# The decay factors of a retention layer off its rotary tables, x centred on VectorE, 92 idle matmuls for 78, and a new order of steps

### What is the reference?

```python
x = x + retention(_layernorm(x))
x = x + ffn(_layernorm(x))

# retention
q, k, v = (proj(Wq), proj(Wk), proj(Wv))             # 16 heads of 8
q, k = _apply_rope(q, cos, sin), _apply_rope(k, cos, sin)
qk = jnp.einsum('bhtd,bhsd->bhts', q, k) * (1.0 / np.sqrt(DH))
qk = qk * decay[None]                                 # gamma_h ** (n - m), 0 above the diagonal
out = jnp.einsum('bhts,bhsd->bhtd', qk, v)
mu = jnp.mean(out, axis=-1, keepdims=True)            # over the 8 of a head
var = jnp.mean((out - mu) ** 2, axis=-1, keepdims=True)
out = (out - mu) * jax.lax.rsqrt(var + EPS)
out = out * gn_weight + gn_bias
return out @ Wo.T

# ffn
h = _rms(x, n1_w)
q, k, v = _rms(heads(wq), qn_w), _rms(heads(wk), kn_w), heads(wv)
attn = softmax(where(causal, q k^T * HD ** -0.5, -inf))
x = x + (attn v) @ wo.T                               # first 32 channels of the sum set to 0
xf = _rms(x, n2_w)
wts = top-2 of softmax(xf @ gate_w.T), divided by their sum
moe = wts[0] * o0(xf) + wts[1] * o1(xf) + wts[2] * o2(xf) + wts[3] * o3(xf)   # 2 to 4 layers each, gelu or silu
return x + moe                                        # first 32 channels of moe set to 0
```

### Which lines change?

The rotary tables are read as they are loaded, by broadcast; the steps `TB` and their tile `turn` are gone. The decay of the key goes onto the values in a new pass of GpSimd behind `V1`; the decay of the query is dropped, and the epsilon of the head norm is scaled in its place, so that the norm's root on ScalarE now takes the variance that VectorE writes and no longer the bare sum. x is centred on VectorE with its mean before `XT`, for which the step `W1` (a matmul, a copy on ScalarE) is gone. The first `LN` and `XT` go in three groups of tiles (1, 1, 2) and no longer in two (2, 2). The final sum of the residuals on GpSimd gets a step of its own, `BS`. The matmuls on zeros are 92: 24 ahead of the second `XT`, 60 from the retention's third output to the attention, 8 at the end; and all steps stand in a new order.

```diff
-LEAD = ((0, 2), (2, 2))
+LEAD = ((0, 1), (1, 1), (2, 2))
...
-WM 4 14, MK, WM 4 1, CV, WM 4 6, LN 0, LN 1, WM 4 10, XT 0, W1, XT 1, Q1 0, TB 0, TB 1, RP 0, TB 2, Q1 1, Q1 2, QT 0, V1 0, KT 0
-W2, RP 1, TB 3, RP 2, V1 1, ST 0, KT 1, QT 1, SC 0 0 + SC 0 1, Q1 3, RP 3, SC 1 0 + SC 1 1, RO 0, WM 4 5, V1 2, CM, QT 2, N1 0
-GV 0, GR 0, GN 0, RO 1, KT 2, ST 1, N1 1, GV 1, ON 0, ST 2, KT 3, GR 1, WO1 0, V1 3, CS, X1 0, WT 0, GN 1, SC 2 0 + SC 2 1
...
-RT 2, OUT 0, U0 2, DA 3, U3 2, L3 1, DA 2, L3 2, DB 1, DB 2, WM 4 7, OUT 1, WM 4 2, OUT 2, WM 4 3
...
+WM 4 2, CV, MK, WM 16 0, LN 0, LN 1, XT 0, WM 4 12, XT 1, LN 2, CM, Q1 0, RP 0, Q1 1, RP 1, XT 2, V1 0, KT 0, Q1 2, QT 0, RP 2
+V1 1, KT 1, V1 2, QT 1, SC 0 0 + SC 0 1, SC 1 0 + SC 1 1, Q1 3, RO 0, W2, RP 3, ST 0, N1 0, GV 0, V1 3, GR 0, KT 2, KT 3, GN 0
+RO 1, ST 1, ON 0, QT 2, N1 1, ST 2, GV 1, GR 1, WO1 0, X1 0, WT 0, SC 2 0 + SC 2 1, SC 3 0 + SC 3 1, Q2 0, HV 0, HR 0, GN 1
+RO 2, RO 3, ON 1, WQ 0, RM 0, HI 1 0, LO 1 0, HI 0 0, LO 0 0, WM 4 10, CS, N1 2, WM 4 18, WO1 1, S2 1 0, GV 2, WT 1, GR 2
+S2 0 0, WM 4 1, X1 1, Q2 1, WQ 1, GN 2, MX 0 0 1, ON 2, HV 1, HR 1, MX 0 0 0, WO1 2, X1 2, WT 2, MX 0 1 0, RM 1, Q2 2, Q2 3
+HV 2, HI 0 1, LO 0 1, WM 4 16, HI 1 1, LO 1 1, MX 0 1 1, MT 0 0, SH 0 0, WM 4 4, HR 2, WM 4 15, WQ 2, S2 0 1, S2 1 1, WM 4 8
+RM 2, HI 1 2, EX 0 0 0 1 + EX 0 0 0 0, LO 1 2, WM 4 5, HI 0 2, MX 1 0 1, MT 0 1, MX 1 0 0, S2 1 2, SH 0 1, LO 0 2, WM 4 13
...
+MX 1 1 0 + MX 1 1 1, S2 0 2, S2 0 3, S2 1 3, MX 2 0 0 1, WM 4 6, Z 0, Z 1, MT 1 0, MX 3 0 0 1 + EX 0 1 0 1, WM 4 19, MT 1 1
+SH 1 0, MX 3 1 1 1, SH 1 1, WM 4 7, EX 0 1 0 0, MX 3 0 1 1 + EX 1 0 0 0, WM 4 9, MX 3 0 1 0 + EX 1 1 0 0
+MX 3 0 0 0 + EX 1 0 0 1, WM 4 11, MX 3 1 0 1 + MX 3 1 1 0, WM 4 14, MT 3 0, SH 3 0, EX 1 1 0 1, MX 3 1 0 0, PV 1 0 0
+MX 2 1 0 1 + EX 3 0 0 1, PV 1 1 0, OT 1, MT 3 1, MX 2 0 0 0, SH 3 1, EX 3 0 1 1 + EX 3 0 0 0, MX 2 0 1 1, PV 0 0 0, MX 2 0 1 0
...
+U3 1, DA 0, DA 1, G 2, U 2, GX 1, U0 1, DB 0, OUT 0, U0 2, H1 2, RT 1, L2 2, DA 3, DA 2, L3 2, DB 1, DB 2, WM 4 3, WM 4 17
+OUT 1, OUT 2
...
-        "decay": np.concatenate([dq, dk], 1).astype(f), "cos": by_token(cos), "sin": by_token(sin),
+        "decay": np.concatenate([dk, EPS_LN * D * dk * dk], 1).astype(f), "cos": by_token(cos), "sin": by_token(sin),
...
-            def centred(k, source, done):
-
-                def run():
-                    await_(done, 1)
-                    await_(loaded[source], 16)
-                    product((f"W{k}",), [mean[:, k - 1, :]], w[f"qkv{k}"], 3 * C)
-                return run
+            def centred():
+
+                await_(scaled_made, 1)
+                await_(loaded["third"], 16)
+                product(("W2",), [mean[:, 1, :]], w["qkv2"], 3 * C)
 
             def xt(h):
                 await_(ident_made, 1)
-                await_(x_loaded[h], 16)
-                transposed(("XT", h), [x_in[:, t, :] for t in chunk(h, LEAD)])
+                await_(S["x_centred"], NTH["LN", h])
+                transposed(("XT", h), [z[:, t, :] for t in chunk(h, LEAD)])
 
             def q1(t):
-                await_(w1_ready, 1)
+                await_(loaded["first"], 16)
...
             def st(t):
 
-                await_(S["v1_ready"], NTH["V1", t])
+                await_(S["v1_scaled"], NTH["V1", t])
...
             def group_root(h):
-                act.wait_ge(S["group_sum"], h + 1)
+                act.wait_ge(S["group_var"], h + 1)
+                at = part(MID, h)
+                A_(flat(group_l[:, at]), flat(group_v[:, at]), ACT.Ln).then_inc(S["group_log"], 1)
+                act.wait_ge(S["group_log"], h + 1)
+                A_(flat(group_y[:, at]), flat(group_l[:, at]), ACT.Exp, scale=-0.5).then_inc(S["group_root"], 1)
...
             def ln(h):
-                dve.wait_ge(x_loaded[h], 16)
+                dve.wait_ge(x_loaded[LEAD[h][0] // PT], 16)
                 moments(x_in, 0, chunk(h, LEAD))
+                for t in chunk(h, LEAD):
+                    last = V.tensor_scalar(z[:, t, :], x_in[:, t, :], mv[:, 0, t, 0:1], None, ALU.subtract)
+                last.then_inc(S["x_centred"], 1)
...
             def rotate(t):
 
-                dve.wait_ge(S[f"turn_ready{t // PT}"], NTH["TB", t])
                 dve.wait_ge(S["lead_root"], NTH["LN", index(LEAD, t)])
                 src, r = source(("Q1", t)), lead_y[:, t:t + 1]
-                parts = lambda ap, k: ap.rearrange("p (h d) -> p h d", d=D)[:, :, D // 2 * k:D // 2 * k + D // 2]
+                whole = lambda ap: ap.rearrange("p (h d) -> p h d", d=D)
+                side = lambda k: slice(D // 2 * k, D // 2 * k + D // 2)
+                factor = lambda name: w[name][:, D * t:D * t + D].unsqueeze(1).broadcast_to([128, 2 * H, D])
                 for k in range(2):
-                    V.scalar_tensor_tensor(parts(sq[:, t, :], k), parts(src[:, 0:2 * C], 1 - k), r, parts(turn[:, t, 1, :], k), ALU.mult, ALU.mult)
-                V.scalar_tensor_tensor(raw[:, t, :], src[:, 0:2 * C], r, turn[:, t, 0, :], ALU.mult, ALU.mult).then_inc(S["rope_read"], 1)
+                    V.scalar_tensor_tensor(whole(sq[:, t, :])[:, :, side(k)], whole(src[:, 0:2 * C])[:, :, side(1 - k)], r, factor("sin")[:, :, side(k)],
+                                           ALU.mult, ALU.mult)
+                V.scalar_tensor_tensor(whole(raw[:, t, :]), whole(src[:, 0:2 * C]), r, factor("cos"), ALU.mult, ALU.mult).then_inc(S["rope_read"], 1)
...
-                V.tensor_scalar(group_v[:, at], group_s[:, at], 1.0 / D, EPS_LN, ALU.mult, ALU.add).then_inc(S["group_var"], 1)
+                V.scalar_tensor_tensor(group_v[:, at], group_s[:, at], 1.0 / D, w["decay"][:, H:2 * H].unsqueeze(1).broadcast_to([128, MID[h][1], H]),
+                                       ALU.mult, ALU.add).then_inc(S["group_var"], 1)
...
-            def rope_table(t):
-
-                if t >= PT:
-                    return
-                dve.wait_ge(x_loaded[0], 16)
-                for k, name in enumerate(("cos", "sin")):
-                    last = V.tensor_tensor(turn[:, t, k, :].rearrange("p (h d) -> p h d", d=D), bc(w["decay"], D),
-                                           w[name][:, D * t:D * t + D].unsqueeze(1).broadcast_to([128, 2 * H, D]), ALU.mult)
-                last.then_inc(S["turn_ready0"], 1)
-
...
-                    dve.wait_ge(S["base_ready"], NTH["Y", c])
+                    dve.wait_ge(S["base_ready"], NTH["BS", c])
...
+            def scaled_values(t):
+
+                if t == 0:
+                    pool.wait_ge(x_loaded[0], 16)
+                pool.wait_ge(S["v1_ready"], NTH["V1", t])
+                rows = values(v1x, t, SHIFT)
+                Q.tensor_tensor(rows, rows, bc(w["decay"][:, 0:H], D), ALU.mult).then_inc(S["v1_scaled"], 1)
...
-                        "Y": residuals})
+                        "BS": residuals})
```

More of the change, by code:

```diff
@@ L69 @@
 TABLE = """
-WM 4 14, MK, WM 4 1, CV, WM 4 6, LN 0, LN 1, WM 4 10, XT 0, W1, XT 1, Q1 0, TB 0, TB 1, RP 0, TB 2, Q1 1, Q1 2, QT 0, V1 0, KT 0
-W2, RP 1, TB 3, RP 2, V1 1, ST 0, KT 1, QT 1, SC 0 0 + SC 0 1, Q1 3, RP 3, SC 1 0 + SC 1 1, RO 0, WM 4 5, V1 2, CM, QT 2, N1 0
-GV 0, GR 0, GN 0, RO 1, KT 2, ST 1, N1 1, GV 1, ON 0, ST 2, KT 3, GR 1, WO1 0, V1 3, CS, X1 0, WT 0, GN 1, SC 2 0 + SC 2 1
-SC 3 0 + SC 3 1, Q2 0, HV 0, HR 0, WM 4 12, ON 1, WQ 0, RM 0, RO 2, RO 3, WO1 1, HI 1 0, WT 1, HI 0 0, X1 1, LO 1 0, N1 2, Q2 1
@@ L74 @@
[L74 to L83, removed]
@@ L84 @@
-U0 0, OT 2, GX 0, WO2 1, Y 1, T2 1, N2 2, L2 0, D3 0, T3 1, AO 2, G 0, WO2 2, XF 1, Y 2, T2 2, T3 2, L3 0, G 1, XF 2, U0 1, U3 0
-H1 0, GT 1, L1 1, L1 2, GX 1, G 2, RT 0, D3 1, DA 0, DA 1, U3 1, D3 2, RT 1, DB 0, L2 1, U 1, H1 1, U 2, H1 2, GT 2, L2 2, GX 2
-RT 2, OUT 0, U0 2, DA 3, U3 2, L3 1, DA 2, L3 2, DB 1, DB 2, WM 4 7, OUT 1, WM 4 2, OUT 2, WM 4 3
+WM 4 2, CV, MK, WM 16 0, LN 0, LN 1, XT 0, WM 4 12, XT 1, LN 2, CM, Q1 0, RP 0, Q1 1, RP 1, XT 2, V1 0, KT 0, Q1 2, QT 0, RP 2
+V1 1, KT 1, V1 2, QT 1, SC 0 0 + SC 0 1, SC 1 0 + SC 1 1, Q1 3, RO 0, W2, RP 3, ST 0, N1 0, GV 0, V1 3, GR 0, KT 2, KT 3, GN 0
@@ new lines @@
+MX 1 1 0 + MX 1 1 1, S2 0 2, S2 0 3, S2 1 3, MX 2 0 0 1, WM 4 6, Z 0, Z 1, MT 1 0, MX 3 0 0 1 + EX 0 1 0 1, WM 4 19, MT 1 1
+SH 1 0, MX 3 1 1 1, SH 1 1, WM 4 7, EX 0 1 0 0, MX 3 0 1 1 + EX 1 0 0 0, WM 4 9, MX 3 0 1 0 + EX 1 1 0 0
+MX 3 0 0 0 + EX 1 0 0 1, WM 4 11, MX 3 1 0 1 + MX 3 1 1 0, WM 4 14, MT 3 0, SH 3 0, EX 1 1 0 1, MX 3 1 0 0, PV 1 0 0
+MX 2 1 0 1 + EX 3 0 0 1, PV 1 1 0, OT 1, MT 3 1, MX 2 0 0 0, SH 3 1, EX 3 0 1 1 + EX 3 0 0 0, MX 2 0 1 1, PV 0 0 0, MX 2 0 1 0
+PV 0 1 0, OT 0, EX 3 0 1 0, N2 1, MX 2 1 1 1 + EX 3 1 1 0, EX 3 1 1 1, Z 2, N2 0, MX 2 1 0 0, PV 3 0 0, AO 0, MT 2 0, SH 2 0
@@ new lines @@
+EX 3 1 0 1 + EX 3 1 0 0, MX 2 1 1 0, PV 3 0 1, WO2 0, Y 0, BS 0, MT 2 1, EX 2 0 1 0, SH 2 1, T2 0, EX 2 0 0 1, EX 2 0 0 0, T3 0
+EX 2 0 1 1, PV 3 1 0, PV 3 1 1, OT 3, EX 2 1 0 0 + EX 2 1 0 1, PV 2 0 0, PV 2 0 1, XF 0, N2 3, EX 2 1 1 1 + EX 2 1 1 0, PV 2 1 0
```

(50 more changed lines are left out.)

### What does the profiler show before the change?

How to read it: one execution, slowest core, us unless ns; L and a number is a source line. 1 busy time by engine, 2 the same in 40 slices (tenths; PEclk the granted TensorE clock), 3 DMA queues, 4 the chain that set the end, 5 groups by cost and what they waited for, 6 DMA issues and landing times.

```text
span 106.9 us, 3221 instructions; the slowest of 8 cores (106.2 to 106.9 us)
## 1 busy us (share of the span) xinstructions
PE 101.8 (95%) x1268; PEld 81.7 (76%) x1268; DVE 79.5 (74%) x257; ACT 66.7 (62%) x168; POOL 43.5 (41%) x94
## 2 busy tenths in 40 slices
PE   5996999999996999999999999999999999999996
PEld 4643767797884768677776778888888899999994
DVE  5599987779787899999999989562224276689481
ACT  5640848779688377856784688979794557123210
POOL 6987047328221072242396014384993142100300
DMA  2999100000000000000000000000000000001001
GB/s 29 259 291 316 81 6 0 3 6 0 9 0 0 0 0 5 6 2 2 5 0 8 0 8 2 0 6 8 0 0 0 0 6 0 0 0 55 0 0 49
DMA packets 1534, 3.10 MB, mean 29 GB/s; under 512 B 176, under 2 KB 1264, under 8 KB 1392
## 3 DMA queue, kind: packets, MB, share of 16 engines
q1 hardware_dynamic: 1376, 2.71, 9.0%
q10 hardware_dynamic: 144, 0.20, 0.6%
HBM read 2.61 MB, written 0.26 MB: 27 GB/s over the span
## 4 chain that ended last, share of the span: by engine, by line
PE 83%; DVE 10%; ACT 3%; issue 2%; DVEq 0%
PE bank L684 16%; PE bank L420 11%; PE bank L648 9%; PE bank L413 7%; PE bank L722 7%; PE bank L691 6%; PE bank L558 6%; PE bank L583 5%; PE bank L476 4%; PE bank L506 3%; DVE mneg L1032 3%; PE bank L546 2%; DVE qk L1019 1%; DVE heads_s L1001 1%; PE bank L529 1%
## 5 line engine op out<-in xcount | busy, mean ns | idle before, releaser
L1032 DVE TENSOR_REDUCE mneg<-bank 128x1 f32<-128x384 f32 (+3 forms) x48 | 25.5, 593 | 1.8 <-PE bank L558 1.7
L838 ACT ACTIVATE p<-bank 128x512 f32<-128x512 f32 (+1 forms) x48 | 21.3, 537 | 4.3 <-PE bank L583 4.2
L1172 POOL TENSOR_SCALAR_AFFINE_SELECT p<-p 128x256 f32<-128x256 f32 x32 | 12.7, 418 | 19.9 <-ACT p L838 19.2
L864 ACT ACTIVATE p<-bank 128x256 f32<-128x256 f32 (+2 forms) x21 | 8.7, 434 | 14.3 <-PE bank L684 14.1
L722 PE MATMUL bank<-zeros 128*128 128x256 bf16 x78 | 12.2, 303 | 1.1 <-DVE zeros L1142 1.1
L558 PE MATMUL bank<-k_s,q_s 32*128 32x128 f32 (+3 forms) x64 | 11.3, 389 | 0.1
L722 PEld LDWEIGHTS bank<-zeros 128*128 128x128 bf16 x78 | 8.0, 108 | 3.9 <-DVE zeros L1142 1.1
L648 PE MATMUL bank<-p,v2x 128*32 128x128 f32 x320 | 10.6, 275 | 0.0
L583 PE MATMUL bank<-q_s,k_s 32*128 32x128 f32 x160 | 10.6, 280 | 0.0
L684 PE MATMUL bank<-p,sb_experts 128*128 128x128 f32 (+1 forms) x60 | 10.3, 313 | 0.0
L684 PE MATMUL bank<-xfT,sb_experts 128*128 128x128 f32 (+1 forms) x54 | 9.8, 315 | 0.0
(11 more groups left out here) (166 smaller groups left out, 205.5 us busy)
## 6 DMA issues: line engine op xcount, KB each, us to landing
sb_experts<-experts_dram SPq DMA_DIRECT2D x1, 1600.0 KB, 9.8
sb_third<-third_dram SPq DMA_DIRECT2D x1, 258.0 KB, 4.8
sb_second<-second_dram SPq DMA_DIRECT2D x1, 194.0 KB, 4.2
sb_first<-first_dram ACTq DMA_DIRECT2D x1, 192.0 KB, 3.9
lead<-x_dram SPq DMA_DIRECT2D x1, 176.0 KB, 3.7
lead<-x_dram SPq DMA_DIRECT2D x1, 128.0 KB, 3.7
q_s<-mT SPq DMA_DIRECT2D x8, 4.0 KB
out_dram<-lead SPq DMA_DIRECT2D x1, 128.0 KB, 1.8
```

Of the source, the lines that this page charges most:

```text
L838: A_(p2[t, x, kp][:, j].rearrange("p a k n -> p (a k n)"), src[:, 0:256 * len(keys(t, kp))], ACT.Exp, scale=float(D) ** -0.5).then_inc(S[" ...
L864: A_(hidden[c][dst][:, 0:blocks, :].rearrange("p m n -> p (m n)"), src[:, 0:128 * len(chunk(c)) * blocks], func, **affine)\
L1032: V.tensor_reduce(out, scores, AX.X, ALU.max, negate=True).then_inc(S["max_read"], 1)
L1172: Q.affine_select(out=diag, in_=diag, compare_op=ALU.is_ge, fill=0.0, base=0, pattern=[[0, 2], [1, 128]], channel_multiplier=-1).then_inc( ...
```

### How fast was the old version?

| | |
|---|---|
| median of 3 runs | 108.82 us (108.75 to 109.05) |
| the profiled execution | 108.76 us, span 106.9 us |
| spans of the 8 cores | 106.2 to 106.9 us |
| granted TensorE clock | 1.0 on every core |
| TensorE busy | 101.8 us, 95% of the span, x1268 |
| VectorE / ScalarE / GpSimd busy | 79.5 / 66.7 / 43.5 us |
| chain that ended last | PE 83%, DVE 10%, ACT 3% |

### What did the forecast say?

TensorE was taken as busy for 95% of the span, with the chain of waits on it for 83%. Sum: 108.8 - 0.5 + 0.3 + 0.3 - 1.1 = 107.8 us, taken as 108.0, range 106.2 to 109.4 us.

### Faster or slower?

New time over old: 1.0115, so slower.

The kernel after takes 110.39 us at the median (110.30 to 110.48), the kernel before 108.78 us on the same chip: 1.0115 times as long, with a 95% interval from 1.0075 to 1.0155. Slower, where 108.0 us was forecast.

The account below looks back on a forecast made before the run.

Parts of the forecast that it names:

- The head: Before the first rotated tile: tables go, four subtractions of 0.31 us come, first rotation about 0.5 us earlier (-0.5 us).
- VectorE alone would set this start: At the first rotation: VectorE, taking all three groups of statistics first, sets its start, not TensorE's dropped 1.49 us weight-centring product.
- The four passes of GpSimd over the values: On GpSimd: two tables lost, four short passes over the values gained, which should stay off the path; no time given.
- The later root of the head norm: Middle norm chains: root waits for the scaled variance, up to 0.6 us later for the first tile, partly covered otherwise; +0.3 us.
- Ten more idle matmuls in the middle: Middle, TensorE: ten more matmuls on zeros, worth up to 1.35 us but mostly filling waits; +0.3 us net.
- The new order: Second block's maxima and first exponents come forward, second weights' product leaves the head; -1.1 us, a guess without a row.
- The other side: Order gives nothing back, later root (0.6) and ten fillers (1.35) land on the chain: 110.2 us; chance of slower 0.24.

### Why was the prediction wrong?

The forecast was 108.0 us, from a sum of four terms; the kernel took 110.39 us against 108.78.

**The head, forecast at -0.5 us: right, and more, but not by the operations alone.** The tables of VectorE went, the subtractions that centre x took 0.29 us each (0.31 had been assumed), and the first rotation starts 0.61 us earlier at the median of the cores. That VectorE alone would set this start held on four of the eight cores; on the others it waited 0.11 to 0.55 us for TensorE's projection. The four passes of GpSimd over the values were to stay off the path. In the kernel after they do, as TensorE nowhere waits for GpSimd, but in the old order they do not: with the new operations and the new head but the old order behind it, TensorE stood 1.78 us before the first state product, waiting for GpSimd, which now scales the values in the same queue in which it copies the keys. The first retention output then came 1.39 us later than before, and that kernel took 112.0 us (110.8 and 111.5 in the two of its five executions in which no core lost the clock). The new order moves this product and the product of the second weights behind the first retention output, which then starts 1.29 us earlier than before. So the gain there belongs to operations and order together.

**The later root of the head norm, forecast at +0.3 us net: right in kind, and somewhat low.** From the variance to the scaling of the first tile it takes 1.75 us instead of 1.38, 0.37 more: logarithm and exponential (0.23 us each in the chain) now follow the scaled variance. In both kernels with the new operations in the old order, the stretch from the first retention output to the last scaling of a head norm is 0.7 us longer than before (17.46 us against 16.76); how much of that is the root alone is not shown. What the sum left out beside it is the product of the second weights (0.93 us) and its copy (0.49 us), which the new order puts into the chain ahead of that norm: another 0.43 us from the first retention output to the variance. Up to the last norm of q and k 1.19 us of the head's 1.29 are spent.

**Ten more idle matmuls in the middle, forecast at +0.3 us net: too low, since the count hid where they went.** Of the matmuls on zeros, 24 stand from 46 to 61 us, in place of 8. There TensorE is full: 12 of these taken away gave back 0.5 to 0.6 us where the clock held, and in five of eight executions the granted clock fell to half on one or more cores and the time was 113.7 to 118.9 us. All 24 taken away gave 123.1 us.

**The new order, forecast at -1.1 us: the step that failed.** It had no row behind it. Bringing maxima and exponents forward was taken for a gain, but VectorE, which reads the maxima, is full from 42 to 60 us in both kernels (17.8 and 17.5 of 18 us), so nearly nothing of it ends earlier: its last maximum ahead of the dense stretch starts 0.22 us earlier, and the last product of TensorE then comes 56.18 us after it, in place of 54.47. From the first retention output on, where the forecast looked for the gain, the order costs 2.1 us: TensorE needs 90.83 us to its last product, 88.75 with the same operations in the old order, 88.05 in the kernel before. What it gives back, 2.7 us, lies ahead of that output, and 1.4 of it only makes good the wait that the new passes of GpSimd make in the old order. Against the same operations in the old order, the new order with its ten more idle matmuls is worth 0.6 us at the last product. That is near the 0.8 of the sum (1.1 less 0.3), but by luck, since it comes from another place; the operations, which the sum had at -0.2, cost 2.1 us there. Either way the forecast put a gain where there is a loss.

**The main cause of the loss** is what TensorE does while VectorE reads the maxima, from 46 to 61 us: 1.9 us more on zeros (2.78 against 0.90) and 1.8 us less real work (12.30 against 14.09), which is then left for a stretch in which TensorE has no wait in which to catch up. From the maximum of tile 2 that starts at 49 us to the last product, the kernel after needs 1.7 us more: 1.1 more on zeros (24 of these matmuls in place of 12), 0.9 more on real work, 0.3 less idle. With the new order kept up to that maximum and the old one put back behind it alone, the kernel took 109.54 us, 1.0052 times the kernel before in place of 1.0115, at full clock throughout, and the distance to the last product shrank from 56.18 to 55.09 us. With the new order kept only up to the last norm of q and k it was 54.68 (that kernel took 109.99 us, since 14 matmuls on zeros at its seam stopped VectorE for 1.1 us). With the new order throughout but 12 of its 24 late matmuls on zeros, as many as the kernel before has there, it was 55.73 on the cores that kept the clock. An estimate from the differences of these distances, taking one part at a time: of the 1.71 us, 0.45 are the 12 more matmuls on zeros (56.18 - 55.73), 0.64 the order of the real steps behind the maximum (55.73 - 55.09), and 0.62 what comes with the new order ahead of it and the seam (55.09 - 54.47). Why the same real matmuls take longer in this order stays open.

**The other side** was named and priced at 110.2 us, by a later root and ten fillers on the chain. The time is close to the measured one by luck in part: at the first tile the root cost 0.37 us and not 0.6, and the order did not give nothing but cost time behind the first retention output, where the fillers were only a part of the loss. The range, 106.2 to 109.4 us, was too narrow for a sum whose largest term was a guess.

### What carries over to other kernels?

When an order of steps is replaced as a whole, add up for each stretch what the engine that is full later has done by the end of it, in real work and in filler; equal times at one step of VectorE (41.25 and 41.15 us here) say nothing of what TensorE still owes. Put filler where TensorE has nothing to run, and real work of other tiles where it has, and take filler away only with the granted clock of all cores in view. A small pass that is moved onto another engine joins that engine's queue: look which copy stands behind it and who waits for that. Price an order of steps and the operations that it serves each alone if you can: here each hid the other's cost.

### What did the runs show that was not expected?

- With all 24 late matmuls on zeros left out, TensorE was busy for 5.35 of 6 us (46 to 52 us) with small products and no wait over 0.31 us, and was then granted half the clock, for 10.3 to 37.6 us depending on the core: so the spans of the cores of one execution ran from 111.0 to 121.8 us. With the 24 among them (128x256 each) TensorE was busy for 5.83 of these 6 us and the clock held on every core, with 12 on most. Whether the idle time or the kind of the products made the difference is not shown.
- Once down in that stretch, it stayed down for very different times. On the slowest core TensorE was busy without a pause, 30.0 of 30 us, and the clock was back only at 89.5 us; on two others it was back at 64 us. In the head of the kernel with the new operations in the old order it was back after 3.4 us.
- A head with 16 idle matmuls kept the clock as long as the product that centred the weights (1.49 us) followed them. With that product gone and 16 of them left, the clock fell for 3.4 us on two of eight cores in the profiled execution, and on five others the first projections were as slow; with 24 neither is seen in any profile. They are no guarantee: the kernel with the new head and the old order behind it has 24 there too, and one core lost some clock in three of its five executions, at a place that no trace shows.
